# Expert blocks with gate and up as separate, already transposed products, first rows normalized on ScalarE, one-hot compares against a count in PSUM

### What is the reference?

```python
x = x + 0.5 * ffn(layernorm(x))
x = x + attn(layernorm(x))          # 4 sequences of 512 tokens, one head of 128
x = x + 0.5 * ffn(layernorm(x))

def ffn(xt):                        # each token takes 2 of the 16 experts
    scores = softmax(xt @ router_w + router_b) + router_bias
    gate = the two highest scores among the two best groups of four experts, else 0
    for w1, b1, w2, b2, w3, b3, ge in experts:        # 512 -> 128 -> 512
        h = silu(xt @ w1 + b1) * (xt @ w2 + b2)
        y = y + ge[:, None] * (h @ w3 + b3)
    z = silu(xt @ sw1 + sb1) * (xt @ sw2 + sb2) @ sw3 + sb3   # shared expert, 256 wide
    return y + z
```

### What does the change do?

- Expert blocks: gate and up are two products with the weights as the stationary operand, so that each comes out with its 128 hidden features on the partitions, and h needs no transpose. Each bias becomes a per-partition number, made for all blocks at once by a small float32 product and two ScalarE copies. TensorE's order becomes gate of block b, output of block b-2, up of block b, transposes of block b+2. h lies in PSUM behind up; ScalarE makes its high part and VectorE its low part. One expert number is read into a register in each pass, in place of four in every fourth.
- The first rows (f0) are normalized by ScalarE as x * rstd + shift, with the shift made by VectorE; the order of the weights' low parts around them changes.
- The preparation of the bf16 bias parts (`bias_parts`) goes. The value bias of the attention enters through the output's bias, once.
- The one-hot tables compare with a float32 copy of the count in PSUM.

```diff
@@ -146,8 +148,10 @@
         xgT = ex1[:, 0:512 * AHEAD].bitcast(F16).rearrange("p (s c v n) -> p s c v n", s=AHEAD, c=KC, v=2)
         yo = ex2[:, :].rearrange("p (s n) -> p s n", s=RING)
         e_silu = ex1[:, 1536:1792].rearrange("p (s n) -> p s n", s=2)
-        e_h = ex1[:, 1792:2048].rearrange("p (s n) -> p s n", s=2)
-        e_hT = work[:, 5632:5888].bitcast(F16).rearrange("p (s v n) -> p s v n", s=2, v=2)
+        gate_bank, up_bank = (lambda b: bank[3 - b % 2]), (lambda b: bank[4 + b % 2])
+        HSLOTS = 4
+        e_hT = [a.bitcast(F16)[:, n * 2 * P:(n + 1) * 2 * P].rearrange("p (v n) -> p v n", v=2)
+                for a in (work[:, 5632:5888], ex1[:, 1792:2048]) for n in range(2)]
...
+            def normalize(g, i):
+
+                j = LN_AT["f0", g, i]
+                if i == 0:
+                    act.wait_ge(shift_s, g + 1)
+                if slot_before(j):
+                    act.wait_ge(tr_s, TR_AT[LN_TILE[slot_before(j)[-1]]] + 1)
+                    act.wait_ge(xn_out[XN_AT[j]], 16 * stores_from(XN_AT[j], range(j)))
+                nc.scalar.activation(xn_slots[XN_AT[j]], x[:, g * GT + i, :], ACT.Identity, bias=shift[:, g, i:i + 1],
+                                     scale=rstd[:, g, i:i + 1]).then_inc(xn_s, 1)
+
...
+                    if u == 0:
+                        for i in range(2):
+                            normalize(2 + m // 2, m % 2 * 2 + i)
...
+            def block_biases(l):
+
+                act.wait_ge(hbp_s, l + 1)
+                for n, scale in ((0, 1.0), (1, WS)):
+                    nc.scalar.activation(hb[:, n, :], bank[2][:, n * NBP:(n + 1) * NBP], ACT.Copy, scale=scale).then_inc(hb_s, 1)
+
             def block_act(l, b):
                 s = b % 2
-                act.wait_ge(egu_s, l * NB + b + 1)
-                nc.scalar.activation(e_silu[:, s, :], bank[3 + s][:, 0:FI], ACT.Silu, scale=1.0 / WS).then_inc(esilu_s, 1)
+                act.wait_ge(eg_s, l * NB + b + 1)
+                if b >= 2:
+                    act.wait_ge(eh_s, l * NB + b - 1)
+                else:
+                    act.wait_ge(hb_s, 2 * (l + 1))
+                nc.scalar.activation(e_silu[:, s, :], gate_bank(b)[:, 0:P], ACT.Silu, bias=hb[:, 0, b:b + 1],
+                                     scale=1.0 / WS).then_inc(esilu_s, 1)
+
+            def block_h_high(l, b):
+
+                act.wait_ge(eh_s, l * NB + b + 1)
+                if b >= HSLOTS:
+                    act.wait_ge(ed_s, l * NB + b - HSLOTS + 1)
+                nc.scalar.activation(e_hT[b % HSLOTS][:, 0, :], up_bank(b)[:, P:2 * P], ACT.Copy).then_inc(ehhi_s, 1)
 
             def block_copy_T(l, b):
                 act.wait_ge(gT_s, l * NB + b + 1)
                 if b >= AHEAD:
-                    act.wait_ge(egu_s, l * NB + b - AHEAD + 1)
+                    act.wait_ge(eu_s, l * NB + b - AHEAD + 1)
                 nc.scalar.activation(xgT[:, b % AHEAD, :, 0, :], bank[b % 2][:, :].rearrange("p (c n) -> p c n", c=KC), ACT.Copy).then_inc(gTc_s, 1)
 
             def experts(l):
                 for b in range(AHEAD - 1):
                     block_copy_T(l, b)
+                block_biases(l)
                 for b in range(NB):
                     block_act(l, b)
                     if b + AHEAD - 1 < NB:
                         block_copy_T(l, b + AHEAD - 1)
+                    block_h_high(l, b)
 
...
@@ -597,12 +638,17 @@
             act.wait_ge(mhalf_s, 1)
             nc.scalar.activation(nmax[:, :], mhalf[:, :], ACT.Silu).then_inc(warm_s, 1)
             act.wait_ge(keep_in_s, 16)
+            for i in range(GT):
+                normalize(0, i)
             for i in range(2):
                 copy_T("f0", 0, i)
             high_parts(0, 1)
             for i in range(2, GT):
                 copy_T("f0", 0, i)
-            high_parts(1, SMALL - 1)
+            high_parts(1, KC)
+            for i in range(GT):
+                normalize(1, i)
+            high_parts(1 + KC, SF)
             act.wait_ge(sb2_s, 1)
             shared_part(0, 0, [("f0", g, i) for g in (1, 2) for i in range(GT)], [("f0", 3, i) for i in range(GT)])
             router_exp(0)
@@ -776,8 +822,7 @@
                 for i in range(GT):
                     for c in range(KC):
                         ins = pe.matmul(bank[5][:, i * P:(i + 1) * P], src[:, c, i * P:(i + 1) * P], wqkv[:, c, 2 * HD:3 * HD],
-                                        start=(c == 0), stop=False)
-                    ins = pe.matmul(bank[5][:, i * P:(i + 1) * P], sel_bv[:, :], b12[:, 0:HD], start=False, stop=True)
+                                        start=(c == 0), stop=(c == KC - 1))
                 ins.then_inc(qkv_s, 1)
 
...
                                                                   skip_runtime_bounds_check_because="counts from 0 on, held to E - 1 by a minimum")
                 return list(ids)
 
-            def block_gate_up(l, b, e):
-                s, r = b % 2, b % AHEAD
-                pe.wait_ge(gTc_s, l * NB + b + 1)
-                if b >= 2:
-                    pe.wait_ge(eh_s, l * NB + b - 1)
-                o = bank[3 + s][:, 0:2 * FI]
-                pe.matmul(o, eoh[:, b:b + 1].to_broadcast([P, P]), b12[:, :], start=True, stop=False)
-                weights = lambda c, v: w12p[:, c, bass.ds(e * (4 * FI) + v * 2 * FI, 2 * FI)]
+            def block_biases(l):
+
+                if l == 0:
+                    pe.wait_ge(eb_s, 16)
+                pe.wait_ge(eid_s, l + 1)
+                for n in range(2):
+                    ins = pe.matmul(bank[2][:, n * NBP:(n + 1) * NBP], eb12[:, n * FI:(n + 1) * FI], eohf[:, :], start=True, stop=True)
+                ins.then_inc(hbp_s, 1)
+
+            def block_in(l, b, e, n):
+
+                r = b % AHEAD
+                o = (gate_bank(b) if n == 0 else up_bank(b))[:, 0:P]
+                weights = lambda c, v: w12p[:, c, bass.ds(e * (4 * FI) + v * 2 * FI + n * FI, FI)]
+                if n == 0:
+                    pe.wait_ge(gTc_s, l * NB + b + 1)
+                    if b >= 2:
+                        pe.wait_ge(esilu_s, l * NB + b - 1)
+                    elif b == 1:
+                        pe.wait_ge(hb_s, 2 * (l + 1))
+                elif b >= 2:
+                    pe.wait_ge(ehlo_s, l * NB + b - 1)
+                elif b == 1:
+                    pe.wait_ge(zc_s, NT * l + GT * BEFORE[l])
                 for c in range(KC):
-                    pe.matmul(o, xgT[:, r, c, 0, :], weights(c, 0), start=False, stop=False)
-                    pe.matmul(o, xgT[:, r, c, 0, :], weights(c, 1), start=False, stop=False)
-                pe.wait_ge(glo_s, l * NB + b + 1)
+                    pe.matmul(o, weights(c, 0), xgT[:, r, c, 0, :], start=(c == 0), stop=False)
+                    pe.matmul(o, weights(c, 1), xgT[:, r, c, 0, :], start=False, stop=False)
+                if n == 0:
+                    pe.wait_ge(glo_s, l * NB + b + 1)
                 for c in range(KC):
-                    ins = pe.matmul(o, xgT[:, r, c, 1, :], weights(c, 0), start=False, stop=(c == KC - 1))
-                ins.then_inc(egu_s, 1)
-
-            def block_h_T(l, b):
-                pe.wait_ge(eh_s, l * NB + b + 1)
-                if b:
-                    pe.wait_ge(ehTc_s, l * NB + b)
-                pe.transpose(bank[5][:, 0:P], e_h[:, b % 2, :], ident).then_inc(ehT_s, 1)
+                    ins = pe.matmul(o, weights(c, 0), xgT[:, r, c, 1, :], start=False, stop=(c == KC - 1))
+                ins.then_inc([eg_s, eu_s][n], 1)
 
             def block_down(l, b, e):
                 s = b % 2
-                pe.wait_ge(ehTc_s, l * NB + b + 1)
+                pe.wait_ge(ehlo_s, l * NB + b + 1)
                 if b >= 2:
                     pe.wait_ge(yo_s, l * NB + b - 1)
                 o = bank[6 + s][:, :]
                 pe.matmul(o, eoh[:, b:b + 1].to_broadcast([P, P]), b3[:, :], start=True, stop=False)
-                product(o, lambda v: e_hT[:, s, v, :], lambda v: w3p[:, bass.ds(e * (2 * D) + v * D, D)], False, True).then_inc(ed_s, 1)
+                product(o, lambda v: e_hT[b % HSLOTS][:, v, :], lambda v: w3p[:, bass.ds(e * (2 * D) + v * D, D)], False, True).then_inc(ed_s, 1)
 
             def experts(l):
                 pe.wait_ge(index_s, l + 1)
@@ -896,21 +952,19 @@
                     block_T(l, b)
                 if l == 0:
                     pe.wait_ge(wlo_s, SMALL + NP)
-                pe.wait_ge(eid_s, l + 1)
-                ids = experts_of(0, 4)
+                block_biases(l)
+                ids = experts_of(0, 2)
                 for b in range(NB + 2):
                     if b < NB:
-                        block_gate_up(l, b, ids[b])
-                    if b % 4 == 2 and b + 2 < NB:
-                        ids += experts_of(b + 2, min(4, NB - b - 2))
+                        block_in(l, b, ids[b], 0)
+                    if b >= 2:
+                        block_down(l, b - 2, ids[b - 2])
```

(97 more changed lines are left out.)

### Where does the old version spend its time?

The page is one execution under the profiler, slowest core; times in us unless marked ns, Lnnn a source line. Parts: engine busy times, 40 slices in busy tenths (PEclk is TensorE's granted clock), DMA queues, the critical chain, the costliest instruction groups (busy, mean ns, idle before and its releaser), DMA issues.

```text
span 672.6 us, 11100 instructions
## 1 busy us (share of the span) xinstructions
PE 552.5 (82%) x3678; PEld 368.9 (55%) x3716; DVE 487.7 (73%) x1009; ACT 230.5 (34%) x457; POOL 329.7 (49%) x296
## 2 busy tenths in 40 slices
PE   1485877849999999809879999989959999999970
PEld 1243333428777777504648566544347777777520
DVE  3888799976777777659887663749847777777588
ACT  1335765243333333103515343453323333333130
POOL 0363354765777776403140303054667677775360
PEclk9988998969999999957999999999979999999985
DMA  8875700044444521083200100110026454520099
GB/s 324 314 290 186 296 1 1 0 156 132 163 157 147 188 95 33 2 308 98 95 32 32 50 14 17 63 48 1 0 68 199 139 165 158 168 96 17 10 382 357
DMA packets 35554, 84.15 MB, mean 125 GB/s; under 512 B 8618, under 2 KB 8746, under 8 KB 34352
## 3 DMA queue, kind: packets, MB, share of 16 engines
q0 software_dynamic: 15040, 33.60, 15.3%
q1 hardware_dynamic: 13408, 37.13, 15.0%
q10 hardware_dynamic: 7056, 12.74, 5.0%
HBM read 61.92 MB, written 37.22 MB: 147 GB/s over the span
## 4 chain that ended last, share of the span: by engine, by line
PE 56%; DVE 27%; issue 6%; ACT 4%; DMA 3%; POOL 3%; ACTq 0%; another core or an unknown queue 0%; DVEq 0%; SPq 0%; POOLq 0%
PE bank L641 13%; PE bank L871 6%; PE bank L872 6%; PE bank L875 6%; PE bank L852 6%; DVE x L963 4%; DVE x L961 4%; DVE w L980 3%; DVE st L989 3%; PE bank L771 2%; PE bank L813 2%; PE bank L890 2%; PE bank L805 2%; PE bank L650 2%; PE bank L868 2%
## 5 line engine op out<-in xcount | busy, mean ns | idle before, releaser
L382 POOL DMA_INDIRECT y_d<-xT,sidx x94 | 95.3, 1014 | 58.5 <-DVE xT L1232 52.9
L376 POOL DMA_INDIRECT work<-xn_d,gidx x94 | 99.4, 1058 | 39.0 <-issue 25.7
L871 PE MATMUL bank<-w,xT 128*128 x376 | 89.1, 277 | 0.0
L872 PE MATMUL bank<-w,xT 128*128 x376 | 89.0, 276 | 0.0
L351 POOL TENSOR_TENSOR rstd<-veps,mhalf 128x4 f32<-128x4 f32 x12 | 13.5, 1121 | 144.8 <-DVE veps L998 144.8
L569 ACT ACTIVATE xT<-bank 128x128 f32<-128x128 f32 x94 | 26.1, 278 | 169.9 <-PE bank L875 169.9
L1211 DVE TENSOR_TENSOR xT<-xT,bank 128x128 f32<-128x128 f32 x94 | 27.0, 287 | 76.5 <-ACT xT L569 76.5
L641 PE MATMUL bank<-xT,sw 128*128 128x512 f16 x336 | 78.7, 393 | 4.4 <-ACT shared L494 2.2
L641 PE MATMUL bank<-w,work 128*128 x282 | 76.2, 379 | 1.6
L1223 DVE TENSOR_TENSOR xT<-bank,xT 128x512 f16<-128x512 f32 x94 | 63.8, 679 | 5.5 <-ACT xT L575 5.5
L852 PE MATMUL bank<-keep,work 128*128 128x128 f32 x376 | 58.5, 279 | 10.7 <-DMA work<-xn_d,gidx 10.7
(11 more groups left out here) (181 smaller groups left out, 1102.8 us busy)
## 6 DMA issues: line engine op xcount, KB each, us to landing
xT<-y_d SPq DMA_DIRECT2D x16, 512.0 KB, 7.4
w<-w_in SPq DMA_DIRECT2D x7, 1024.0 KB, 6.4
xn_d<-xn ACTq DMA_DIRECT2D x20, 256.0 KB, 2.0
work<-y_d SPq DMA_DIRECT2D x10, 512.0 KB, 7.5
x<-x_in SPq DMA_DIRECT2D x4, 1024.0 KB, 12.9
out<-x ACTq DMA_DIRECT2D x16, 256.0 KB, 5.6
w<-w_in SPq DMA_DIRECT2D x1, 3584.0 KB, 11.6
xn_d<-work ACTq DMA_DIRECT2D x12, 256.0 KB, 2.2
```

What stands on the lines that cost most here:

```text
L376: pool.indirect_dma_start(xg[:, s, :], None, xn_d[l][:, :], bass.IndirectOffsetOnAxis(ap=gidx[:, b:b + 1], axis=0), bounds_check=last_toke ...
L382: pool.indirect_dma_start(y_d[l][:, :], bass.IndirectOffsetOnAxis(ap=sidx[:, b:b + 1], axis=0), yo[:, s, :], None, bounds_check=last_resul ...
L871: pe.matmul(o, xgT[:, r, c, 0, :], weights(c, 0), start=False, stop=False)
L872: pe.matmul(o, xgT[:, r, c, 0, :], weights(c, 1), start=False, stop=False)
```

### How long did it take before?

| | before |
|---|---|
| time, median of 3 runs | 675.87 us (675.8 to 677.84) |
| the profiled execution's own time | 674.91 us |
| its span in the profile | 672.6 us |
| TensorE busy, weight load busy | 552.5 us (82%), 368.9 us (55%) |
| VectorE, GpSimd, ScalarE busy | 487.7 us (73%), 329.7 us (49%), 230.5 us (34%) |
| chain that ended last, by engine | PE 56%, DVE 27%, issue 6%, ACT 4%, DMA 3%, POOL 3% |

### What happened to the run time?

The kernel now needs 5.0% more time.

The changed kernel takes 710.09 us (709.1 to 712.71, 4 runs) against 676.6 us beside it: a ratio of 1.0499 with a 95% interval of 1.0464 to 1.0535. It is 33.5 us slower. The profiled execution took 710.78 us.

A forecast was written before the change was run, and what follows sets the result against it. TensorE was taken to pace the expert blocks, with GpSimd close behind at a 2.66 us floor. Blocks 16 us, compares 4, bias preparation and normalizing 5, less 1 for copies, gave 24 us: 652 us, between 643 and 665.

The forecast's parts named there:

- the sum: Whole kernel: 16 us from the expert blocks + 4 + 5 - 1 ahead of them = 24 us, to 652 us.
- TensorE's block falls to about 2.61 us: Expert blocks: bias product and transpose of h go, about 0.11 us each; weight loads stay hidden, products cost the same.
- The slow side: Expert blocks: more loads, register addresses and number reads leave TensorE waiting 0.35 us a block: 2.96 us, 680 us; slower: 0.09.
- GpSimd's floor: Expert blocks: scatter and gather, 1.019 + 1.029 us, plus 0.304 us idle before either: at least 2.66 us a block.
- The gains ahead of the blocks: Before the expert blocks: 4 us from compares, perhaps 5 us from bias preparation and normalizing, about 1 us back for copies.
- the one-hot compares with the count in PSUM: Ahead of the blocks: compares about a third shorter, some 4 us in layer 0, nothing in layer 1.
- the work taken off VectorE: Ahead of the blocks: removed bias preparation and normalizing given to ScalarE, perhaps 5 us, called the weakest term.
- the new bias copies: Ahead of the blocks: copies of the new biases, costing about 1 us.

### Why was the prediction wrong?

**The main cause.** The new blocks are paced by TensorE's instruction stream, which the sum had left out. A block has sixteen weight addresses that register instructions work out one by one, where it had eight for gate and up, and reads an expert number from SBUF in every pass, where it read four in every fourth. It takes both to fall behind GpSimd, whose two transfers need 2.65 us a block. With up's eight addresses fixed and the reads kept, a block took 2.65 us and the kernel 656.9 us; with the numbers read 32 at once and all addresses kept, a block took 2.71 us between the reads. Together they make 3.31 us, where the kernel before needs 2.83. The loss lies in the products with computed addresses: from 210 to 275 us the first eight of up's twelve products took 0.97 us on average and those of gate 0.61, against 0.45 and 0.45 with up's addresses fixed, 0.68 us more in a block. That a read uses up a lead of the stream over the engine, and the computed addresses keep it from coming back, is inferred from these distances; no row shows the lead. In layer 0 the blocks lasted from 145.06 to 300.24 us, against 148.76 to 283.81 before, 20 us longer, and in layer 1 from 515.53 to 668.80 us, against 499.41 to 633.39, 19 us longer. The whole change costs 33.5 us; its other parts alone, but for the removed bias preparation, gain 4.4 us, so the blocks cost about 38.

**The step that failed** is "I take a load as hidden behind 128 columns and the products as unchanged. TensorE's block falls to about 2.61 us". Its first half held: a product of 128 columns and its own weight load started 0.055 us apart wherever the stream was not behind, with fixed addresses and with computed ones, and the blocks then ran at GpSimd's pace or close to it. What failed is the step from the time that the products' columns need to the time of a block: products with computed addresses came up to 0.125 us apart behind each read, and a block took 3.31 us. The row that the step went by, 32 loads and products of 48 columns within 0.82 us in the table stage, has fixed addresses and no read, so it could not show this.

**The slow side.** The forecast named this very case, more addresses from registers and a read in each block, with a chance of 0.09 and 680 us, priced at 0.35 us in a block beyond 2.61. It was the case that came, and its mechanism was right; it measured about 0.7 us beyond 2.61, so it was priced at half of what it cost.

**GpSimd's floor** was forecast as 2.66 us a block, from its two transfers and the idle time of 0.304 us before each. With the addresses fixed it was 2.65 us: that term held, and with expert 0's weights at fixed addresses in place of the chosen ones the kernel took 656 to 657 us, close to the 652 forecast.

**The gains ahead of the blocks** were sized 4 us for the one-hot compares with the count in PSUM, 5 us for the work taken off VectorE, less 1 us for the new bias copies. The kernel before with these parts alone, its bias preparation kept, was 4.4 us faster. There the compares did get a third faster (3.24 to 2.29 us each): 13.2 us of table work, begun at 117.34 us (117.30 before), became 8.6. Of these 4.6 us 3.0 arrived at VectorE's first step behind the table product, TensorE's product of the one-hot tables that sorts the token-expert pairs into blocks (128.20 against 131.19 us). TensorE comes to it only behind 48 products of the shared expert, at 127.19 us (127.15 before); there it had waited 2.86 us for the second half of the tables, and no more could be gained. In the changed kernel the table work also began 3.2 us earlier (114.11 us), and all of that went into a wait of VectorE: 5.48 us for the product, with the same step at 128.21 us. So the 18 us that were taken off VectorE's busy time in the first 140 us bought little: the router's first reduction came 1.8 us sooner (70.83 against 72.62 us), the first weight split after 87 us only 0.7 us sooner (87.39 against 88.05), in both kernels behind ScalarE's high parts. Removing the bias preparation shows no gain of its own: the last weight split ahead of the blocks ends at 145.01 us with it removed and at 144.84 us with it kept, and gate's first product starts at 146.07 us where the kernel with it kept starts its block at 146.12.

**Before, the same reads were free.** The kernel before also reads four numbers in every fourth pass, and its blocks follow at an even 2.83 us. That its stream, with half the addresses, had lead enough to hide them is argued from this and from the kernel with up's addresses fixed, which has as many computed addresses as the kernel before; no run added reads to the kernel before. The price of one address alone was not isolated either: the eight of up are worth at least (3.31 - 2.65) / 8 = 0.08 us each, with a read in every pass.

### What carries over to other kernels?

- An engine that the profile shows as busy to 99% can still be starved by its own instruction stream, as TensorE was here (39.91 of 40 us busy). Look at the distance between the starts of equal instructions: two distances for one shape, 0.125 and 0.055 us, were the sign, and a run with fixed addresses showed what lay behind it.
- When an operand with a run-time offset is split or moved to another operand, count the distinct addresses per pass and the reads of registers, not only the columns; and try the pass once with fixed addresses, which prices the stream by itself.
- A shorter step on one engine is worth only what the next engine, working in its own order, is ready to take: here 4.6 us less of table work gave 3.0, and starting it 3.2 us earlier gave nothing more.

### What did the runs show of the hardware?

- A long read of expert numbers into TensorE's registers stops the engine: 6.82 us in layer 0 and 5.60 us in layer 1 for 32 numbers, 3.48 us in both for 15, together 0.21 us a number. A read of one number left no gap of the engine (up's first product started 0.65 us behind the first of the three products ahead of it, the same as with up's addresses fixed); what showed was the distance between the products behind it.
- A pair of weight load and product of 128 columns in float16, each with a fresh weight tile, ran at 0.055 us at a granted clock of 1.00. The Trainium skill, "TensorE: Matmul & The Clock Gate", section "Back-to-back issue gap", gives about 81 ns for such a pair in a real kernel and about 56 ns for the isolated product. These traces have the lower one in a real kernel, with the loads; the 0.125 us is neither of the two.
- A compare of 2,048 float16 elements with both inputs in SBUF took 3.24 us, with one of them as float32 in PSUM 2.29 us; for 768 elements 1.96 and 0.95 us. Every one of the SBUF compares had GpSimd at work beside it for part of its time, and the place in memory may not be all of it: a multiplication of 768 elements with both inputs in SBUF took 0.96 us where GpSimd was idle at its start (122.52 us) and 1.90 us where GpSimd was at work (128.62 us); with one input in PSUM it took 0.95 us in either case. GpSimd's four additions beside the compares took 7.25 us before and 4.94 us in the changed kernel. No run has the SBUF compares with GpSimd idle.

```profile
122.52 0.96 DVE L1182 TENSOR_TENSOR work<-work,keep 128x768 f16<-128x768 f16 x1
128.62 1.90 DVE L1182 TENSOR_TENSOR work<-work,keep 128x768 f16<-128x768 f16 x1
114.43 7.25 POOL L369 TENSOR_TENSOR x<-x,work 128x512 f32<-128x512 f32 x4 [1.37 <-ACT work L518]
```
```profile
114.43 4.94 POOL L376 TENSOR_TENSOR x<-x,work 128x512 f32<-128x512 f32 x4 [2.08 <-ACT work L539]
```
